# Last block joined to the attention before it, its product in three FP32R terms, quad 1's stacks loaded a block earlier

## The diff under test

Quad 1's stacks get room in the weights of block 2 that are done with, and block 2 itself issues their loads, k on SyncE's queue and q on ScalarE's, each after a wait for quad 1's stores. Before, SyncE issued both at the start of the attention block.

```diff
 # block 2, SyncE
                     store_last(sp, 1)
+                    sp.wait_ge(b_q1, 2 * 16)
+                    load_stacks(sp, 1, None, quad1_k, slice(0, S), c_ld[1])
 # block 2, ScalarE
                     store_last(act, 0)
+                    act.wait_ge(b_qo, (TILES // 2 - 1) * STORES * 16)
+                    act.wait_ge(b_dn, TILES)
+                    act.wait_ge(b_q1, 2 * 16)
+                    load_stacks(act, 1, quad1_q, None, slice(0, S), c_ld[1])
 # attention, SyncE
-                    sp.wait_ge(b_q1, 2 * 16)
-                    load_stacks(sp, 1, qs[1], ks[1], slice(0, S), c_ld[1])
```

```diff
+        CHUNKS = ((1, 0, 0), (2, 0, 1), (3, 1, 0), (4, 1, 1), (5, 2, 0), (6, 2, 1), (10, 3, 0))
                 if n == QUADS - 1:
-                    used.update({u: "unit" for u in range(SLOTS - 1)})
+                    used[2] = "unit"
+                    def evacuate(k, c, half):                      # VectorE
+                        nc.vector.tensor_copy(high, psum[:, bank, :]).then_inc(d_ch, 1)
+                        dve.wait_ge(d_ch, k + 1)
+                        nc.vector.tensor_tensor(low, psum[:, bank, :], high.bitcast(F32), ALU.subtract).then_inc(d_ct, 1)
+                    def product(t):                                # TensorE
                         for c in range(KC):
+                            for k, (lhs, rhs) in enumerate(((high, wo_h), (high, wo_l), (low, wo_h))):
+                                nc.tensor.matmul(psum[:, Y_BANK + t % Y_RING, :], lhs, rhs[:, c, :],
+                                                 start=(c == 0 and k == 0), stop=False)
-                    turn(0)
-                    for t in range(TILES):
-                        if t + 1 < TILES:
-                            turn(t + 1)
-                        pe.wait_ge(d_ct, t + 1)
-                        for c in range(KC):
-                            nc.tensor.matmul(psum[:, Y_BANK + t % Y_RING, :], ct[:, t % 2, c, :], wo[:, c, :],
-                                             start=(c == 0), stop=False)
+                    product(0)
+                    add_bias(0, Y_BANK).then_inc(d_p, 1)
+                    values(QUADS - 1, NBATCH - 1, (QUADS - 1) % 4)
+                    for t in range(1, TILES):
+                        if t == 2:
+                            turned(*TAIL, T_BANK).then_inc(c_tt, 1)
+                        elif t == 3:
+                            pe.wait_ge(c_ac, before_step(QUADS - 1) + 1)
+                            turn_chunk(len(CHUNKS), KC - 1, 1, T_BANK + 1)
+                        product(t)
                         add_bias(0, Y_BANK + t % Y_RING).then_inc(d_p, 1)
```

```diff
+                    for t in range(TILES - OWN_TILES):             # GpSimd
+                        j, s = t % OWN_TILES, t // OWN_TILES
+                        pool.wait_ge(d_z, t + 1)
+                        share_of = own_z[:, j, :] if s == 0 else mine_of[:, j, :]
+                        nc.gpsimd.tensor_scalar(share_of, xs[:, t, :], share[:, s:s + 1], None,
+                                                ALU.mult).then_inc(d_pick, 1)
+                        if s:
+                            nc.gpsimd.tensor_tensor(own_z[:, j, :], own_z[:, j, :], mine_of[:, j, :],
+                                                    ALU.add).then_inc(d_pick, 1)
 # VectorE, tile by tile
                         second_scale(t - 1)
-                        pick(t - 1)
+                        if t - 1 >= TILES - OWN_TILES:
+                            pick(t - 1)
```

More of the change, by code:

```diff
@@ L199, in load_stacks @@
                                  .rearrange("(h d) s -> d h s", d=HD)).then_inc(done, 16)
+        down_h, down_l = (sb(f"down_{a}", [P, N_UP, E], F32R) for a in "hl")
+        q_rooms, k_rooms = ([a[:, k:k + N_UP // 2, :].rearrange("p k n -> p (k n)") for k in (N_UP // 2, 0)]
+                            for a in (down_h, down_l))
+        quad1_q, quad1_k = (a[0].bitcast(BF16).rearrange("p (h s) -> p h s", s=S) for a in (q_rooms, k_rooms))
+        c_ld = [sem(f"c_ld{u}") for u in range(4)]
         b_stack = whole.enter_context(ExitStack())
@@ L1431, in layers @@
         b_stack.close()
-        wo = sb("wo", [P, KC, E])
+        wo_room = sb("wo", [P, KC * E])
+        wo, wo_h, wo_l = (a[:, :].rearrange("p (k n) -> p k n", n=E) for a in (wo_room, quad0_q_room, quad0_k_room))
         bo = sb("bo", [P, E])
@@ L1512, in schedule @@
                     yield "pv", m - 1
+                for k, (after, c, half) in enumerate(CHUNKS):
+                    if after == m:
+                        yield "chunk", k
         PIECE_BANKS = (4, 5, 6)
         PV_BANK = 7
+        TAIL_BANK = SLOTS - 1
+        CHUNKS = ((1, 0, 0), (2, 0, 1), (3, 1, 0), (4, 1, 1), (5, 2, 0), (6, 2, 1), (10, 3, 0))
         PT_RING = 4 * QH
         def pv_bank(n, half):
-            return SLOTS - 1 if (n, half) == TAIL else PV_BANK
+            return TAIL_BANK if (n, half) == TAIL else PV_BANK
         def follows(n):
@@ L1564, in layers @@
         with ExitStack() as sc_:
-            qs = [quad0_q] + [sb(f"qs{u}", [P, QH, S], BF16, stack=sc_) for u in range(1, 4)]
-            ks = [quad0_k] + [sb(f"ks{u}", [P, QH, S], BF16, stack=sc_) for u in range(1, 4)]
+            q_rooms.append(sb("qs3", [P, QH * S // 2], F32R, stack=sc_)[:, :])
+            k_rooms.append(sb("ks3", [P, QH * S // 2], F32R, stack=sc_)[:, :])
+            qs, ks = ([first] + [a.bitcast(BF16).rearrange("p (h s) -> p h s", s=S) for a in rooms]
+                      for first, rooms in ((quad0_q, q_rooms), (quad0_k, k_rooms)))
             pt = sb("c_pt", [P, PT_RING, 512], stack=sc_)
@@ L1592, in layers, with carved @@
             LOADS = STACKS
+            small = sb("d_small", [P, 1244], stack=sc_)
+            bias_rest = sb("d_bias_rest", [P, 2, 2, E], stack=sc_)
+            bias_high = sb("d_bias_high", [P, 2, 2, E], BF16, stack=sc_)
+            bias_parts = sb("d_bias_parts", [P, 2, E], BF16, stack=sc_)
+            def carved(room, shapes):
+                at_, found = 0, []
+                for shape, dt in shapes:
+                    n = math.prod(shape) * (2 if dt == BF16 else 4) // 4
+                    a = room[:, at_:at_ + n]
+                    if dt == BF16:
+                        a = a.bitcast(BF16)
+                    if len(shape) > 1:
+                        names = "abc"[:len(shape)]
+                        a = a.rearrange(f"p ({' '.join(names)}) -> p {' '.join(names)}", **dict(zip(names, shape)))
+                    found.append(a)
+                    at_ += n
+                assert at_ <= room.shape[1]
+                return found
@@ new lines, in layers, with picks_done @@
+            d_tp = sem("d_tp")
+            d_ct = sem("d_ct")
+            d_ch = sem("d_ch")
+            d_wo = sem("d_wo")
+            d_p = sem("d_p")
+            d_pick = sem("d_pick")
+            mine_of = junk[:, :, :].bitcast(F32).rearrange("p u n -> p (u n)").rearrange("p (j n) -> p j n", n=E)
+            def picks_done(t):
+                return t + 1 + max(0, t + 1 - OWN_TILES)
+            d_bias = sem("d_bias")
+            d_var = sem("d_var")
+            d_sd = sem("d_sd")
@@ new lines, in layers @@
+            d_z = sem("d_z")
+            d_w = sem("d_w")
+            d_own = sem("d_own")
+            d_set = sem("d_set")
+            d_sum = sem("d_sum")
+            d_mw = sem("d_mw")
+            d_lg = sem("d_lg")
+            d_le = sem("d_le")
+            d_ex = sem("d_ex")
+            d_tm = sem("d_tm")
+            d_xt = sem("d_xt")
+            d_at = sem("d_at")
+            d_st = sem("d_st")
+            d_p4 = sem("d_p4")
+            d_o = sem("d_o")
+            d_out = sem("d_out")
@@ new lines, in layers, with split_bias @@
+            d_v = sem("d_v")
+            d_g = sem("d_g")
+            Y_BANK, Y_RING, M_BANK, L_BANK = 0, 4, 6, 7
+            A_BANK, T_BANK = 3, 4
+            LO_PARTS = 32
+            def split_bias(eng, nc_eng, which, bias, chain, done):
+                high, rest = bias_high[:, which], bias_rest[:, which]
+                chain.link(nc_eng.tensor_copy(high[:, 0, :], bias[:, :]))
+                chain.link(nc_eng.tensor_tensor(rest[:, 0, :], bias[:, :], high[:, 0, :], ALU.subtract))
+                chain.link(nc_eng.tensor_copy(high[:, 1, :], rest[:, 0, :]))
+                chain.mark(nc_eng.tensor_copy(bias_parts[0:32, which, :], high[0:32, 0, :]))
+                chain.mark(nc_eng.tensor_copy(bias_parts[32:64, which, :], high[32:64, 1, :]))
+                nc_eng.tensor_tensor(bias_parts[64:96, which, :], rest[64:96, 0, :], high[64:96, 1, :],
+                                     ALU.subtract).then_inc(done, 1)
@@ L1642, in _ @@
                     sp.wait_ge(c_mrow, QUADS * 48)
+                    for t in range(OWN_TILES):
+                        sp.wait_ge(d_o, t + 1)
+                        sp.dma_start(out[t * P:(t + 1) * P, :], yo[:, t, :]).then_inc(d_out, 16)
```

(110 more changed lines are left out.)

322 lines of the change are left out of this document (87 added, 235 removed).

## What the kernel has to compute

```python
x = x + _layernorm(_L0_attn_ref(_layernorm(x), ...))      # block 1
x = x + _layernorm(_L0_ffn_ref(_layernorm(x), ...))       # block 2 of the arithmetic
x = x + _layernorm(_L1_attn_ref(_layernorm(x), ...))      # causal attention, 32 heads of 16
x = x + _layernorm(_L1_ffn_ref(_layernorm(x), ...))       # linear layer, LoRA experts by a router

def _L1_attn_ref(hidden_states, qkv_w, qkv_b, out_w, out_b):
    q, k, v = jnp.split(hidden_states @ qkv_w + qkv_b, 3, axis=-1)   # then heads, _rope(q), _rope(k)
    scores = jnp.einsum('bqhd,bkhd->bhqk', q, k) * scale + (1.0 - causal) * MASK_VAL
    ctx = jnp.einsum('bhqk,bkhd->bqhd', jax.nn.softmax(scores, axis=-1), v).reshape(b, s, e)
    return ctx @ out_w + out_b                            # the product that the change rewrites

def _L1_ffn_ref(x, W, b, A, B, router_W, router_b):
    routing = softmax(x[:, 107:-1, :].mean(axis=1) @ router_W.T + router_b)
    return x @ W.T + b + lora(x, A, B, routing)
```

## The kernel as it stood

| | before |
|---|---|
| median of the runs | 634.82 us |
| the profiled execution, its own time | 637.74 us |
| its span (slowest core) | 635.8 us |
| spans of the 8 cores | 626.2 to 635.8 us |
| mean granted TensorE clock of the cores | 0.940 to 0.949 |
| TensorE, VectorE, ScalarE, GpSimd busy | 92%, 75%, 44%, 39% |
| attention's first TensorE work, last VectorE work | 335.75 us, 576.23 us |
| last block, from its first work to its last | 576.52 us to 633.36 us |

### Its profile

How to read it: one execution, slowest core, us unless ns; L and a number is a source line. 1 busy time by engine, 2 the same in 40 slices (tenths; PEclk the granted TensorE clock), 3 DMA queues, 4 the chain that set the end, 5 groups by cost and what they waited for, 6 DMA issues and landing times. The chain is left out here.

```text
span 635.8 us, 10261 instructions; the slowest of 8 cores (626.2 to 635.8 us)
## 1 busy us (share of the span) xinstructions
PE 582.8 (92%) x3378; PEld 350.8 (55%) x3378; DVE 474.5 (75%) x1193; ACT 281.8 (44%) x632; POOL 246.5 (39%) x381
## 2 busy tenths in 40 slices
PE   7988879999999988999755899999999999998996
PEld 3566547999999977888511343333434333324433
DVE  4679967756564697887787798999999899306884
ACT  1243332313131522223200486877878687893222
POOL 0689636215151505965604233342523325243000
PEclk8999978999999999999855699999999999998999
DMA  7622105500000020155639896472826402000000
GB/s 214 205 66 66 34 0 68 158 1 2 0 1 1 2 66 34 66 166 171 194 76 165 146 167 93 73 100 37 134 40 96 151 12 61 3 1 1 1 1 33
DMA packets 46027, 46.19 MB, mean 73 GB/s; under 512 B 7699, under 2 KB 32917, under 8 KB 45974
## 3 DMA queue, kind: packets, MB, share of 16 engines
q1 hardware_dynamic: 43328, 44.32, 31.7%
q10 hardware_dynamic: 2646, 1.21, 0.9%
HBM read 34.31 MB, written 11.01 MB: 71 GB/s over the span
## 5 line engine op out<-in xcount | busy, mean ns | idle before, releaser
L1711 ACT ACTIVATE c_pt<-psum 128x512 f32<-128x512 f32 (+3 forms) x384 | 158.2, 502 | 40.9 <-PE psum L1856 40.5
L186 DVE CUSTOM_DVE_ANT_0 c_junk<-psum,mixed 128x512 bf16<-128x512 f32 (+2 forms) x232 | 106.7, 490 | 9.9 <-PE psum L177 7.9
L1666 POOL TENSOR_SCALAR_AFFINE_SELECT c_pt<-c_pt 128x128 f32<-128x128 f32 x256 | 70.9, 292 | 84.1 <-ACT c_pt L1711 81.1
L189 DVE TENSOR_REDUCE row_mx<-psum 128x1 f32<-128x512 f32 x128 | 87.5, 684 | 15.8 <-PE psum L177 15.5
L177 PE MATMUL psum<-ks,qs 96*128 96x512 bf16 (+3 forms) x288 | 83.0, 339 | 5.9 <-DMA qs<-q_scr 5.7
L1856 PE MATMUL psum<-qs,ks 99*128 99x512 bf16 (+3 forms) x288 | 79.2, 328 | 2.8 <-DMA qs<-c_mp 2.6
L1878 PE MATMUL psum<-c_pt,vs 128*32 128x512 f32 (+3 forms) x768 | 78.7, 496 | 2.0 <-ACT c_pt L1711 2.0
L1856 PEld LDWEIGHTS psum<-qs,ks 99*128 99x128 bf16 x288 | 25.3, 97 | 50.2 <-ACT c_pt L1711 34.0
L1112 POOL TENSOR_TENSOR b_room<-b_room 128x256 f32<-128x256 f32 x32 | 22.0, 695 | 74.6 <-ACT b_room L1185 70.8
L177 PEld LDWEIGHTS psum<-ks,qs 96*128 96x128 bf16 x288 | 28.5, 99 | 36.9 <-DVE row_mx L186 13.5
L533 POOL TENSOR_TENSOR a_prod<-a_qkv 128x2048 f32<-128x2048 f32 x8 | 39.2, 4899 | 20.0 <-DVE a_qkv L389 20.0
(11 more groups left out here) (275 smaller groups left out, 1235.9 us busy)
## 6 DMA issues: line engine op xcount, KB each, us to landing
ks<-k_scr SPq DMA_DIRECT2D x36, 128.0 KB, 5.4
qs<-q_scr SPq DMA_DIRECT2D x36, 128.0 KB, 7.9
v_scr<-b_v SPq DMA_DIRECT2D x8, 512.0 KB, 3.7
vs<-v_scr SPq DMA_DIRECT2D x8, 512.0 KB, 9.7
stage<-in_w SPq DMA_DIRECT2D x6, 512.0 KB, 9.8
stage<-in_up SPq DMA_DIRECT2D x4, 512.0 KB, 11.2
stage<-in_down SPq DMA_DIRECT2D x4, 512.0 KB, 3.9
q_scr<-b_room SPq DMA_DIRECT2D x6, 256.0 KB, 3.0
```

Source lines behind the costliest of these rows:

```text
L186: return nc.vector.tensor_tensor_reduce(out=junk[:, 0:w], in0=psum_part[:, 0:w], in1=causal[:, 512 - w:512], scale=1.0, scalar=-3.4e38, op ...
L189: return nc.vector.tensor_reduce(most, psum_part[:, 0:w], X_AXIS, ALU.max)
L1666: nc.gpsimd.affine_select(out=blk, in_=blk, compare_op=ALU.is_ge, fill=0.0, base=0, pattern=[[1, P]], channel_multiplier=-1).then_inc(c_af, 1)
L1711: nc.scalar.activation(pt[:, p % PT_RING, 0:w], psum[:, line_bank[k], 0:w], ACT.Exp, scale=SCALE3).then_inc(c_ex, 1)
```

## Timing with the edit

Run time went up by 2.8%.

| | before | after |
|---|---|---|
| times that the ratio rests on | 633.56, 634.82 us | 651.33, 652.55 us |
| ratio after / before, 95% interval | | 1.028 [1.022, 1.034] |
| profiled execution, its own time | 637.74 us | 651.33 us |
| its span (slowest core, core 1) | 635.8 us | 649.6 us |
| the six cores 2 to 7, spans | 626.2 to 634.3 us | 628.3 to 637.5 us |

The account below looks back on a forecast made before the run. TensorE's chain of waits was taken to bound the last block, VectorE after the change. Sum: 634.8 - 12 (last block) + 2.5 (last quad) + 3.5 (first border) = 628.8 us, range 621 to 637.

Parts of the forecast that it names:

- 12 us gained in the last block: Last block: the last tile's statistics begin at 602 us instead of 613.9, 12 us earlier.
- FP32R lets TensorE off the critical path and VectorE bounds the tiles: Last block's tiles: with FP32R matmuls TensorE needs 3.3 us a tile, so VectorE, allowed 3.5 us, bounds the stage.
- The first statistics come 7.6 us earlier by starting the product in the attention: Start of last block: tile 0's product runs inside the attention's tail; first statistics near 575.5 us, against 583.1.
- The last quad loses 2.5 us to the chunks and four banks: Attention's last quad: seven transpose chunks of about 0.6 us on TensorE and only four piece banks cost an estimated 2.5 us.
- Seven tiles take 3.5 us each and the late context work 2.1 us: Last block, first to last tile's statistics: seven tiles at 3.5 us plus 2.1 us of late context work.
- way to the slow side: GpSimd contention holds VectorE at 4.1 us a tile, border costs 5 us or more, last quad 6: about 639 us.
- What follows the tiles keeps its length: After the last tile's statistics, to the program's end: the remaining work was to take as long as before.
- The border costs 3.5 us, since every engine waits for the issue of quad 1's loads: First border, block 2 to attention: load issues delay TensorE's scores; peaks of quad 0 come 5 us later, partly hidden: 3.5 us.

## Review

### Why the prediction was wrong

The forecast was 628.8 us, from 12 us gained in the last block, 2.5 us given back in the last quad and 3.5 us at the first border. Measured were 651.3 and 652.6 us (1.028 [1.022, 1.034]), and with both kernels repeated side by side 1.007 [1.002, 1.012].

**The main cause of the measured 2.8% is the granted clock, in code that did not change.** Cores 0 and 1 had a granted clock of 0.81 from about 20 to 182 us, in blocks 1 and 2 (0.79 to 0.83 over each of the first two 100 us, before 0.93 and 0.97), and the slowest core came out of block 2 11.0 us later, 80% of the 13.8 us between the spans of the two profiles, or 62% of the 17.8 us between the times that the 2.8% rests on (634.8 and 652.6). That it does not need the change is shown by the kernel before, which on one chip took 644.8 to 649.6 us in seven of seven executions with two or four cores at about 0.90; and with both kernels side by side on another chip the kernel after is only 0.7% slower. What brings this clock stays open, and so does whether the kernel after meets low clocks more often (5 of 10 executions there, 14 of 41 of the kernel before).

**The change itself costs about 5 us instead of giving 6**, from the end of block 2's scores to the end of the program (299.5 to 304.2 us, repeated 299.7 to 305.0). Point by point:

- *FP32R lets TensorE off the critical path and VectorE bounds the tiles:* right from tile 1 on, where VectorE no longer waits for TensorE's products. At tile 0 it waits for ScalarE, see below.
- *The first statistics come 7.6 us earlier by starting the product in the attention:* right in kind, with 6.5 us. From the last exponential to the first statistics 9.4 us became 2.9. But the last exponential came 8.9 us later in the last quad, so nothing was left.
- *The last quad loses 2.5 us to the chunks and four banks:* this step failed, with the largest error. The sum had no term for GpSimd's split of a bias ahead of the last quad's masks. It ran until 5.3 us after the first exponentials had begun and held the values for 3.65 us. With the split behind the masks, the quad was 5.4 us shorter. The remaining 3.5 us are near the 2.5 forecast.
- *Seven tiles take 3.5 us each and the late context work 2.1 us:* the second failed term. The stretch of tiles fell by 2.1 us instead of the 4.2 of the forecast (28.7 measured, 26.6 forecast, 30.8 before). Three things moved it.
  - In the four tiles in which GpSimd adds, a tile took 3.92 us: a 128x32 operation of 0.30 us took 1.24 us there and ended together with the addition. Without the addition all were 0.30, three of these four tiles took 3.06 us and the last 3.43, and the stretch was 3.1 us shorter. The prediction knew this contention, but only in its way to the slow side (4.1 us a tile); its sum allowed 0.15 us a tile for it. The Trainium skill, "SBUF — State Buffer", Who interferes with whom, says that VectorE and GpSimd share a pair of SBUF ports as an exclusive lock and that the loser waits in full. The end of addition and 128x32 operation at 612.04 and 612.07 us, within 0.03 us of each other, agrees.
  - The sum had no term for ScalarE at tile 0. Ahead of the square root that VectorE needs there, ScalarE now copies the last context and loads its function table (1.28 us), which before the change lay ahead of the first statistics. VectorE waited 2.34 us, and the step from the statistics to the addition took 3.45 us instead of 1.55, in every profile with the joined block. No run takes this wait out, so its 1.9 us are read from the traces and not shown by a change.
  - VectorE's own work was put too high, which hid part of the other two misses: the 4.2 us of idle time were spread over eight tiles, but 1.32 of them stood ahead of tile 0, and a tile in the middle idled 0.71 of its 4.60 us. That leaves 3.9 us of own work and not 4.1; without pick and addition it was 3.06 and not 3.35.

  With all picks on VectorE the stretch was 29.1 us against 28.7: giving four picks of 0.74 us and two of 0.48 us to GpSimd gained 0.4 us.
- *What follows the tiles keeps its length:* failed by 1.1 to 1.5 us. TensorE, now ahead of VectorE, pauses before the last products, and the granted clock was 0.68 and 0.75 there (1.2 GHz for a part of it); the first product of the last layer took 4.25 us instead of 3.67. Without the addition, tiles of 3.06 us, the stretch was 13.9 us again.
- *The border costs 3.5 us, since every engine waits for the issue of quad 1's loads:* the mechanism was right. TensorE stood still for 9.1 us where it had waited 2.4 before, and its wait for the stacks shrank from 5.71 to 0.89 us. The size was smaller: 2.5 us, give or take 0.8, over four executions with the loads in block 2 and four with the loads in the attention block.

With the bias split behind the last masks, quad 1's loads back in the attention block and all picks back on VectorE, the changed part took 295.6 us, 3.9 less than before the change. So the join and the three-term product pay, and two smaller moves made with them took more than that, the split (5.4 us) and the loads (2.5 us); the third, the picks, gave 0.4 us. This is shown by stretches of traces; the timed ratio of that kernel, 0.985 [0.956, 1.014], doesn't settle it alone.

### What to carry to other kernels

When work moves to an engine that looks idle, find what it must do next and when: its average (39% busy before) hid that the split stood in its order ahead of masks that were due. Offloading from VectorE to GpSimd counts only for what GpSimd's two-input operations don't take back, so look for short VectorE operations that end when a GpSimd one does. When two blocks are joined, follow what the second one did early: here a load of ScalarE's function table came to stand between the first statistics and the square root that waits for it. And compare stretches between fixed marks on all cores before a ratio is believed: 2.8% was measured here, and the changed code accounts for 5 of 635 us, 0.8%.

### What the runs showed of the hardware

- On cores 0 and 1 the granted clock was 0.81 from about 20 to 182 us, but for short dips, while cores 2 and 3 of their die kept 0.93 to 0.94 in the mean; block 2 took about 230 us on the two and about 220 on the others.
- Around the wait of 3.65 us of TensorE's value matmuls the granted clock fell, to 0.57 in the 8 us from 568 us on.
- GpSimd's addition of 128x512 (1.28 us) lengthened a 128x32 operation of VectorE by 0.93 us. The other way round, a VectorE subtraction of 128x2048 was running when GpSimd's cast of 128x512 took 2.38 us; a cast of the same size took 0.61 us alone.
- A load of ScalarE's function table took 1.28 us, and VectorE's wait of 2.34 us at tile 0 spans it.
